# Layer 1 of a four-layer decoder: summary products between halves, absolute sums split anew, output product ahead of the rest of the summary

**Profiler page.** The page is one execution under the profiler, slowest core; times in us unless marked ns, Lnnn a source line. Parts: engine busy times, 40 slices in busy tenths (PEclk is TensorE's granted clock), DMA queues, the critical chain, the costliest instruction groups (busy, mean ns, idle before and its releaser), DMA issues. The chain is left out here.

```text
span 592.5 us, 7604 instructions; the slowest of 8 cores (581.9 to 592.5 us)
## 1 busy us (share of the span) xinstructions
PE 473.4 (80%) x2895; PEld 284.8 (48%) x2895; DVE 329.7 (56%) x697; ACT 253.6 (43%) x422; POOL 82.8 (14%) x46
## 2 busy tenths in 40 slices
PE   0896895999997979747345977896799979989985
PEld 0262352444445844532222446483577446764852
DVE  4969999999652655576784057136651116241013
ACT  2719293467756733489764013032243002560110
POOL 0524003600000000001040000069500000000000
PEclk9999898899998979557575765697899989999799
DMA  8662000002102339982604999016920197550000
GB/s 234 233 207 81 2 4 0 5 2 69 78 0 60 138 101 340 345 265 64 222 1 159 238 275 323 23 54 229 293 49 1 44 347 265 201 191 1 0 1 15
DMA packets 13125, 76.44 MB, mean 129 GB/s; under 512 B 4545, under 2 KB 5305, under 8 KB 8192
## 3 DMA queue, kind: packets, MB, share of 16 engines
q1 hardware_dynamic: 12672, 75.83, 39.9%
q10 hardware_dynamic: 416, 0.12, 0.1%
HBM read 75.51 MB, written 0.43 MB: 128 GB/s over the span
## 5 line engine op out<-in xcount | busy, mean ns | idle before, releaser
L790 PE MATMUL psum<-weights,l0f_ident 128*128 128x512 bf16 x225 | 55.9, 399 | 13.2 <-DVE weights L639 13.2
L115 POOL TENSOR_TENSOR row_rstd<-row_rstd,const_mhalf 112x1 f32<-112x1 f32 x12 | 6.6, 551 | 397.4 <-DVE row_rstd L123 397.4
L639 DVE TENSOR_SCALAR weights<-weights 128x1024 bf16<-128x1024 bf16 (+1 forms) x115 | 46.7, 469 | 2.7 <-PE psum L790 2.2
L869 ACT ACTIVATE l0f_signs<-weights,l0f_threshold 128x1024 bf16<-128x1024 bf16 (+1 forms) x45 | 45.6, 1100 | 0.4 <-PE psum L783 0.4
L869 ACT ACTIVATE weights<-weights,l0f_threshold 128x1024 bf16<-128x1024 bf16 x40 | 42.5, 1149 | 3.0 <-POOL weights L584 3.0
L790 PEld LDWEIGHTS psum<-weights,l0f_ident 128*128 128x128 bf16 x225 | 22.6, 102 | 43.1 <-DVE weights L639 16.6
L584 POOL TENSOR_TENSOR weights<-weights,l0f_rscale 128x1024 bf16<-128x1024 bf16 (+1 forms) x16 | 33.6, 2122 | 31.5 <-DVE l0f_rscale L662 31.5
L783 PE MATMUL psum<-l0f_signs,l0f_half_step 128*128 128x512 bf16 x85 | 21.7, 396 | 14.7 <-ACT l0f_signs L869 14.7
L1949 POOL TENSOR_TENSOR weights<-weights 128x2048 f32<-128x2048 f32 x7 | 31.7, 4527 | 12.4 <-DVE l2a_qk L1922 11.9
L579 ACT COPY weights<-psum 128x512 bf16<-128x512 bf16 x33 | 25.6, 844 | 10.4 <-PE psum L568 10.4
L153 PE MATMUL psum<-weights,l2a_xnT 128*112 128x512 f32 x40 | 25.0, 793 | 2.1 <-ACT l2a_xnT L1747 0.7
(11 more groups left out here) (485 smaller groups left out, 938.8 us busy)
## 6 DMA issues: line engine op xcount, KB each, us to landing
weights<-in_l2f_factors SPq DMA_DIRECT2D x8, 1024.0 KB, 14.6
weights<-in_l1f_gate SPq DMA_DIRECT2D x2, 2048.0 KB, 13.3
weights<-in_l1f_up SPq DMA_DIRECT2D x1, 4096.0 KB, 28.7
weights<-in_l1f_down SPq DMA_DIRECT2D x1, 4096.0 KB, 27.8
weights<-in_l2x_wo SPq DMA_DIRECT2D x1, 4096.0 KB, 15.3
weights<-in_l3a_wo SPq DMA_DIRECT2D x1, 4096.0 KB, 21.3
weights<-in_l0a_w SPq DMA_DIRECT2D x1, 3104.0 KB, 17.8
weights<-in_l3a_wqu SPq DMA_DIRECT2D x1, 3072.0 KB, 13.0
```

Source lines behind the costliest of these rows:

```text
L639: dve.tensor_scalar(step[made % SLOTS][:, 0:width_of(q)].rearrange("p (k e) -> p k e", e=BLOCK), raw_blocks[:, blocks_of(q), :], least[k], ...
L790: ins = pe.matmul(code_sum[q % 2][:, c:c + 512], ident16[:], step[made % SLOTS][:, c:c + 512], start=False, stop=last)
L869: act.activation(sign[made % SIGN_SLOTS][:, 0:width_of(q)], raw_blocks[:, blocks_of(q), :].rearrange("p k e -> p (k e)"), ACT.Sign, bias=t ...
```

**Old kernel.**

| what | us |
| --- | --- |
| time before, median of 3 runs (lowest to highest) | 593.84 (589.95 to 593.93) |
| profiled execution, its own time | 594.29 |
| span of the slowest core in it (all cores 581.9 to 592.5) | 592.5 |
| layer 1 in the trace, start of its first work to its last sum of rows | 215.5 to 323.4 |
| TensorE busy over the span | 473.4 (80%) |
| VectorE busy | 329.7 (56%) |
| ScalarE busy | 253.6 (43%) |

**Computes.**

```python
# L1 attention: per token, 16 heads of a difference of two softmaxes over 32 head maps
att = jax.nn.softmax(einsum('bnqd,bnkd->bnqk', q, k))          # 32 x 32 scores per token
diff = att[:, :, :H, :H] - lam * att[:, :, H:, H:]
out = einsum('bnah,bhnd->bnad', diff, v)
out = out * rsqrt(mean(out * out, -1) + EPS) * (1.0 - LAM_INIT)
x = x + out.reshape(b, n, DIM) @ Wo.T + bo

# L1 cross block: a summary row of the context, added to the normed rows
states = scan(s = sigmoid(decay) * s + ctx @ W_in.T + b_in)
summary = mean(states @ W_out.T + b_out, axis=1)
y = layernorm(x) + summary
x = x + layernorm(y) * gamma + beta

# L1 feed-forward: weights rounded to -1, 0, 1 by the mean of their absolute values
s = 1.0 / clip(mean(abs(w)), EPS)
qw = clip(round(w * s), -1, 1) / s                             # gate, up, down: 512 x 2048 each
h = silu(bit_linear(x, w_gate)) * bit_linear(x, w_up)
x = x + bit_linear(rms_norm(h), w_down)
```

**Change tried.** Steps are put in another order on four engines; which eighths of the absolute sums ScalarE and VectorE take is changed (gate 8 and 0, up 5 and 3, down 6 and 2); the waits on them follow; six products that only keep TensorE at work are added; the last product waits for one quarter of its weight at a time.

```diff
@@ -986,10 +986,6 @@
         turn_heads(dve, 2, kT).then_inc(s["turned"], 1)
 
         for half in range(2):
-            if half:
-                dve.wait_ge(s["proj"], 3)
-                dve.transpose(vT.rearrange("p t e -> p e t"),
-                              bank[3][:, :].rearrange("p (h e) -> p e h", h=H).unsqueeze(2).broadcast_to([P, VD, 2, H])).then_inc(s["turned"], 1)
             t = tokens(half)
             dve.wait_ge(s["scores"], half + 1)
             link(dve.tensor_scalar(e[:, t, :], bank[1 + half][:, 0:TH * M].rearrange("p (t k) -> p t k", k=M),
@@ -997,8 +993,10 @@
             link(dve.tensor_reduce(mx[:, t], e[:, t, :], AXX, ALU.max))
             dve.tensor_tensor(e[:, t, :], e[:, t, :], mx[:, t].unsqueeze(2).broadcast_to([P, TH, M]),
                               ALU.subtract).then_inc(s["shifted"], 1)
-        for half in range(2):
-            t = tokens(half)
+            if not half:
+                dve.wait_ge(s["proj"], 3)
+                dve.transpose(vT.rearrange("p t e -> p e t"),
+                              bank[3][:, :].rearrange("p (h e) -> p e h", h=H).unsqueeze(2).broadcast_to([P, VD, 2, H])).then_inc(s["turned"], 1)
             dve.wait_ge(s["exps"], half + 1)
             link(dve.tensor_reduce(rs[:, t], e[:, t, :], AXX, ALU.add))
             link(dve.reciprocal(rs[:, t], rs[:, t]))
@@ -1013,7 +1011,7 @@
         x = g.x[:, 0, :]
         link(dve.tensor_tensor(x, x, bo[:], ALU.add))
         tern.means(dve, 0)
-        tern.rounds(dve, 0, range(0, 3))
+        tern.rounds(dve, 0, range(0, 1))
         dve.wait_ge(s["heads"], 1)
         for n in range(2):
             for r in range(G):
@@ -1023,12 +1021,11 @@
         dve.wait_ge(s["head_rows2"], 1)
         rows = oT[:].rearrange("p c t -> p (c t)")
         dve.tensor_tensor(square, rows, rows, ALU.mult).then_inc(s["square"], 1)
-        tern.rounds(dve, 0, range(3, 4))
-        tern.abs_sums_dve(dve, 1, range(6, 8))
+        tern.rounds(dve, 0, range(1, 3))
         dve.wait_ge(s["scales"], 2)
         dve.tensor_tensor(rows, rows, scales, ALU.mult).then_inc(s["o_out"], 1)
-        tern.means(dve, 1)
-        tern.rounds(dve, 1, range(0, 3))
+        tern.rounds(dve, 0, range(3, 4))
+        tern.abs_sums_dve(dve, 1, range(5, 8))
         dve.wait_ge(s["y"], 1)
         dve.tensor_tensor(x, x, bank[0][0:S, :], ALU.add).then_inc(s["x_done"], 1)
         dve.wait_ge(s["x_done"], 1)
@@ -1058,6 +1055,7 @@
                 ins = pe.matmul(bank[3][:, :], xnT[:, c, :], w[:, c, 2 * D:3 * D], start=c == 0, stop=c == DC - 1)
             if half:
                 ins.then_inc(s["proj"], 1)
+                next(summary)
             pe.wait_ge(s["turned"], 2)
             for j in range(TH):
                 t = half * TH + j
@@ -1065,7 +1063,6 @@
                     rows = slice(r * Q, r * Q + HD)
                     ins = pe.matmul(bank[1 + half][quarter(r), j * M:(j + 1) * M], qT[rows, t, :], kT[rows, t, :], start=True, stop=True)
             ins.then_inc(s["scores"], 1)
-        next(summary)
         next(summary)
 
         pe.wait_ge(s["turned"], 3)
@@ -1077,18 +1074,18 @@
                     ins = pe.matmul(bank[1][quarter(r), t * H:(t + 1) * H], vT[quarter(r), t, :],
                                     diff[quarter(r), t, :], start=True, stop=True)
             if not half:
+                next(summary)
                 tern.total(pe, 0)
+                next(summary)
         ins.then_inc(s["heads"], 1)
-        next(summary)
         pe.wait_ge(s["square"], 1)
         for r in range(G):
             ins = pe.matmul(bank[2][quarter(r), 0:DC * S], g.ones[quarter(r), 0:Q], square[quarter(r), :], start=True, stop=True)
         ins.then_inc(s["square_sum"], 1)
-        tern.total(pe, 1)
-        next(summary)
         pe.wait_ge(s["wo_in"], 32)
         pe.wait_ge(s["o_out"], 1)
         rows_matmul(pe, bank[0][0:S, :], oT, wo).then_inc(s["y"], 1)
+        tern.total(pe, 1)
         next(summary)
 
     def scalar(act, summary, tern):
@@ -1104,24 +1101,25 @@
         for half in range(2):
             act.wait_ge(s["shifted"], half + 1)
             act.activation(e[:, tokens(half), :], e[:, tokens(half), :], ACT.Exp, scale=SCALE).then_inc(s["exps"], 1)
-        tern.abs_sums(act, 0, range(4, 6))
+            if not half:
+                tern.abs_sums(act, 0, range(4, 8))
+                next(summary)
         next(summary)
-        tern.abs_sums(act, 0, range(6, 7))
+        tern.abs_sums(act, 1, range(0, 1))
         next(summary)
-        tern.abs_sums(act, 0, range(7, 8))
-        tern.abs_sums(act, 1, range(0, 6))
+        tern.abs_sums(act, 1, range(1, 3))
         act.wait_ge(s["heads"], 1)
         for n in range(2, 4):
             for r in range(G):
                 ins = gather_heads(act.copy, n, r)
         ins.then_inc(s["head_rows2"], 1)
-        next(summary)
         act.wait_ge(s["square_sum"], 1)
         act.activation(scales, bank[2][:, 0:DC * S], ACT.Ln, scale=1.0 / VD / (1.0 - LAM_INIT) ** 2,
                        bias=bias[:, 0:1]).then_inc(s["scales"], 1)
         act.wait_ge(s["scales"], 1)
         act.activation(scales, scales, ACT.Exp, scale=-0.5).then_inc(s["scales"], 1)
         act.preload_act_table_set("silu_and_others")
+        tern.abs_sums(act, 1, range(3, 5))
         tern.bounds(act, 0, range(0, 4))
 
     return sync, late_sync, vector, gpsimd, tensor, scalar, s
@@ -1254,6 +1252,7 @@
         x = g.x[:, 0, :]
         norm_scales(dve, link, g, s["var"], s["rstd"])
         norm_rows(dve, g, 0, y, s["xn"])
+        tern.means(dve, 1)
         dve.wait_ge(s["xn"], 1)
         dve.wait_ge(s["scale_in"], 32)
         link(dve.tensor_tensor(x, x, beta, ALU.add))
@@ -1261,13 +1260,13 @@
         link(dve.tensor_tensor(y, y, g.l1_spread[0:S, :], ALU.add))
         ln_stats(dve, link, y, st2, s["var2"])
         dve.scalar_tensor_tensor(y, y, st2[:, 6:7], gamma, ALU.subtract, ALU.mult).then_inc(s["y"], 1)
-        tern.rounds(dve, 1, range(3, 4))
+        tern.abs_sums_dve(dve, 2, range(6, 7))
         dve.wait_ge(s["y"], 1)
         dve.wait_ge(s["rstd2"], 1)
         dve.scalar_tensor_tensor(x, y, st2[:, 8:9], x, ALU.mult, ALU.add).then_inc(s["x_done"], 1)
         dve.wait_ge(s["x_done"], 1)
         row_stats(dve, g, 0, s["stats"])
-        tern.clips(dve, 0, range(4))
+        tern.rounds(dve, 1, range(0, 4))
         dve.wait_ge(s["stats"], 1)
 
     def gpsimd(pool):
@@ -1333,9 +1332,9 @@
 
     def total(self, pe, i):
 
-        pe.wait_ge(self.s["abs_sums"], (8, 14, 22)[i])
+        pe.wait_ge(self.s["abs_sums"], (8, 13, 19)[i])
         if i:
-            pe.wait_ge(self.s["abs_sums2"], 2)
+            pe.wait_ge(self.s["abs_sums2"], (0, 3, 5)[i])
             pe.wait_ge(self.s["means"], i)
         cols = slice(i * self.SUMS, (i + 1) * self.SUMS)
         pe.matmul(self.sums[i], self.g.ones[:], self.asum[:, cols], start=True, stop=True).then_inc(self.s["totals"], 1)
@@ -1416,7 +1415,10 @@
 
     def vector(dve, tern):
         link = Link(dve, s["dve_link"])
-        norm_scales(dve, link, g, s["var"], s["rstd"])
+        link(dve.bn_aggr(g.mv[:, 0, :], g.six[:, 0, :]))
+        dve.tensor_scalar(g.rstd[:, :, 0], g.mv[:, :, 1], LN_EPS, None, ALU.add).then_inc(s["var"], 1)
+        tern.abs_sums_dve(dve, 2, range(7, 8))
+        dve.wait_ge(s["rstd"], 1)
         norm_rows(dve, g, 0, xn, s["xn"])
         dve.wait_ge(s["xn"], 1)
         link(dve.tensor_reduce(sm[:, 0:1], xn, AXX, ALU.max, apply_absolute_value=True))
@@ -1424,6 +1426,7 @@
         link(dve.reciprocal(sm[:, 1:2], sm[:, 0:1]))
         link(dve.tensor_scalar(sm[:, 1:2], sm[:, 1:2], 127.0, None, ALU.mult))
         to_whole(dve, link, xn, sm[:, 1:2], whole_h[:, 0:D], q, s["q"])
+        tern.clips(dve, 0, range(PARTS))
         tern.clips(dve, 1, range(PARTS))
         tern.means(dve, 2)
         for i in range(2):
@@ -1441,7 +1444,6 @@
         dve.wait_ge(s["square"], NF)
         link(dve.tensor_reduce(hm[:, 3:4], hm[:, 5 + NF:5 + 2 * NF], AXX, ALU.add))
         dve.tensor_scalar(hm[:, 3:4], hm[:, 3:4], 1.0 / I, RMS_EPS, ALU.mult, ALU.add).then_inc(s["mean_sq"], 1)
-        tern.rounds(dve, 2, range(2, 3))
         dve.wait_ge(s["scaled"], NF)
         link(dve.tensor_reduce(hm[:, 5 + NF - 1:5 + NF], scaled_h[:, I - FN:I], AXX, ALU.max, apply_absolute_value=True))
         link(dve.tensor_reduce(hm[:, 0:1], hm[:, 5:5 + NF], AXX, ALU.max))
@@ -1454,9 +1456,11 @@
             cols = slice(n * I // 2, (n + 1) * I // 2)
             to_whole(dve, link, scaled_h[:, cols], hm[:, 1:2], whole_h[:, cols], hq[:, cols], s["hq"])
             if n == 0:
-                tern.rounds(dve, 2, range(3, 4))
+                tern.clips(dve, 2, range(0, 2))
+                tern.rounds(dve, 2, range(2, 3))
+        tern.rounds(dve, 2, range(3, 4))
         link(dve.tensor_scalar(hm[:, 4:5], hm[:, 0:1], mean[0:S, 2:3], 1.0 / 127, ALU.mult, ALU.mult))
-        tern.clips(dve, 2, range(PARTS))
```

(12 more changed lines are left out.)

**Effect.** The kernel now needs 0.64% more time.

The changed kernel takes 597.36 us as the median of 20 runs, the kernel before 594.21 us; the ratio is 1.0064, 95% interval 1.0042 to 1.0087, some 3.8 us slower. The forecast was 592.0 us, 586.5 to 596.5.

What follows compares the result with a forecast made beforehand. No engine is full, so the order of the work sets the end. Attention's sum some 6 us earlier, copy 1 us late, about 2.6 back at the stage's end: net some 2 us faster, 592.0 us, range 586.5 to 596.5.

Steps and rivals of the forecast that it cites:

- The pauses: TensorE's short products, second half of scores (3.87 us) and of values (3.84): first pause filled, second gone, heads 3 us earlier.
- The output product ahead of the summary: Attention's output product: no longer behind 3.5 us of summary, loses about 1 to a slower clock; sum 6 us earlier.
- The give-back: From attention's sum to ScalarE's copy: late second-weight roundings give back most of the gain; copy near 292, 1 us late.
- The end of the stage: At the stage's end: finer wait for the third weight and roundings off the chain give back about 2.6 us.
- The other side: Strongest way to slower: pause in values stays, heads 1 us late, ScalarE's queue behind, 597 us; slower by over 1% 0.08.

**Why the prediction was wrong.**

The main cause of the outcome is the place of the second weight's four roundings. Behind the cross block's statistics they let ScalarE idle (4.44 us on core 4) and push its bounds and absolute sums back; from the attention's sum to ScalarE's copy of the turned rows the changed kernel needs 23.3 us, the kernel before 16.7, and the kernel ends 3.8 us later. Shown both ways: put late in the kernel before, alone, the roundings made it 1.57% slower (1.0084 to 1.0231); put early again in the changed kernel they bring sum to copy down to 17.0 us on every core of two profiles and layer 2's first sum 7.0 and 7.7 us forward, and with the third weight's load held back as well, the ratio to before went from 1.0070 (1.0032 to 1.0107) to 0.9958 (0.9918 to 0.9999).

The prediction had this loss in its sum, and about its size. It missed because it set 4 us too much against it: it took the outcome to be some 2 us faster, and of the 5.6 us to the measured 3.8 us slower, 4.0 are missing at the heads already.

Step by step, with medians of eight cores:

- The pauses. The prediction had TensorE's first pause among the short products filled, the second gone, and the heads come 3 us earlier. This is the step that failed: the second did not go. Pauses of 3.35 and 2.51 us stand inside the values of the changed kernel (core 4), and the heads came 1.0 us later. The first did shrink, from 3.0 to 5.3 us on the eight cores to 0.6 to 2.4; but all pauses ahead of the heads still add up to 7.44 us per core as a median, where there were 8.85, and 5.8 us of the summary's products (core 4) that stood behind the heads now stand ahead of them. Long products ahead of a pause do not take it away, since the pauses inside the values lie 127 products apart on all cores, whatever the products; with the 4 MB load of the third weight held back the one in the second half was gone on all eight cores, and the heads came 2.7 us earlier. The time did not follow there (ratio to before 1.0070), as an absolute sum on VectorE then waited up to 3.5 us for that weight and the late roundings stayed: what the 4 us are worth in time, no run shows alone. The Trainium skill says on its page "Runtime: NRT & Kernel Launch", section "Instruction fetch mechanics", that instructions come in blocks of 256 and that the cost of crossing a block is "mostly hidden". The trace agrees with the block (127 weight loads and 127 products between pauses, one 16 KB packet at each), not with hidden: up to 4.81 us in the changed kernel.
- The output product ahead of the summary. Forecast: 3.5 us won, 1 lost to a slower clock. From heads to sum the kernel before took 15.5 us, the changed one 12.9, so 2.6 us were won; the product took 5.13 us at a mean granted clock of 0.71 instead of 4.38 at 0.81. Right, in the way and about in the size.
- The give-back. Forecast: from 6 us early at the sum to 1 us late at the copy, 7 us; measured 6.6. The mechanism and the size were right; one term was a little too large (four roundings of 4.86 us in place of clips of 2.49 are 2.4 us more on VectorE, not 2.7). Since the 4 us of the heads were missing, the copy came 5.0 us late and not 1. That the copy itself binds was not right: with it put ahead of ScalarE's absolute sums it came 3.6 us earlier and the layer's end did not (112.1 against 110.9 us).
- The end of the stage. Forecast 2.6 us back; from copy to last bound 2.1 came back. But layer 1's end is not what layer 2 waits for: on all cores of both kernels its first sum waits for a small load behind 4 MB that the last bound releases, some 20 us before. The prediction took no account of it. From that load's issue to the first sum it takes 20.9 us before and 20.7 after, so of the 1.9 us by which layer 1 ended late and the 2.9 of its last bound, the latter is passed on. The Trainium skill, page "DMA: Bandwidth & Descriptors", section "Queues, rings and completion order", says that descriptors are consumed in ring order on each DMA engine; the traces agree, as layer 2's first small load landed 11.9 us after its issue behind the 4 MB (core 4 of the changed kernel) and 4.0 us with the 4 MB put behind it (core 0 of the kernel before).
- The other side. The way in which the prediction saw a slower end, the pause staying, heads 1 us late, 597 us, is what came about, by that mechanism. It was put outside the range, which ended at 596.5 us: nothing in the rows tied the pauses to the order of the products, and the count between them could have been read beforehand.

Open: with the roundings put early again and all else of the change kept, layer 2 began 4.3 us earlier than before, but the time shows nothing of it (1.0015, 0.9958 to 1.0072). In its profile of 596.31 us two cores took 83.9 and 81.7 us from layer 3's first sum of rows to the end, at a granted clock of 0.81 and 0.84, the other six 75.3 or 75.4 us at 0.95 or 0.96; the slowest core sets the time. With the last load moved behind layer 2's first loads, six cores of the kernel before had such a stretch. Why the clock falls there, and whether an earlier layer 2 has a part in it, was not tried.

**What to carry to other kernels.**

Count the instructions between two unexplained pauses before moving work around them: if the count is the same each time, moving the work only moves the pause; here one went when the load beside it was held back, at the price of a later weight. When a step is put later on one engine, follow the other engine that feeds on it to the end of its list, and then to the load which that list releases: the next stage may wait for that and not for the stage's own result.

**What was not expected of the hardware.**

TensorE's pauses for instructions came at boundaries 127 or 128 pairs of weight load and product apart, as long as 6.07 us on one core (the changed kernel with its last load moved) beside a full DMA load, ended 1.1 to 1.6 us after a 16 KB packet of instructions had arrived, and were absent in the second half of the values once the 4 MB load was held back. Not every boundary had one: five of eight cores of the kernel before crossed one without. Moving one load of 4 MB behind layer 2's own first loads took the wait ahead of layer 2's first sum from 11.50 to 14.91 us on the eight cores to 8.31 us on seven of them. A VectorE product that takes 0.4 us alone took 4.7 us where it began together with a GpSimd sum of 4.5 us, and ended 0.25 us behind it.
